# Reordering one layer's softmax attention and another layer's gated recurrence inside a megakernel

### What is the reference?

```python
# first attention (layer 0): 32 query heads of 64, 8 key/value heads, causal, rotary embedding
q = (x @ Wq.T + bq).reshape(B, S, NUM_HEADS, HEAD_DIM).transpose(0, 2, 1, 3)
k = (x @ Wk.T + bk).reshape(B, S, NUM_KV, HEAD_DIM).transpose(0, 2, 1, 3)
v = (x @ Wv.T + bv).reshape(B, S, NUM_KV, HEAD_DIM).transpose(0, 2, 1, 3)
q = apply_rope(q)
k = apply_rope(k)
scores = jnp.einsum('bkgsd,bktd->bkgst', qg, k) * SCALE
scores = scores * key_weights.reshape(1, NUM_KV, GROUP, 1, 1)
scores = jnp.where(causal, scores, -jnp.inf)
a = jax.nn.softmax(scores, axis=-1)
o = jnp.einsum('bkgst,bktd->bkgsd', a, v)
...
return o @ Wo.T + bo

# second attention (layer 1): a gated linear recurrence over 320 channels
h = jax.nn.silu(jnp.einsum('bld,rd->blr', x, w1) + b1)
...
r = jax.nn.sigmoid(jnp.einsum('bld,ed->ble', x, wa) + ba)
i = jax.nn.sigmoid(jnp.einsum('bld,ed->ble', x, wx) + bx)
log_a = -C_RGLRU * r * jax.nn.softplus(lam)
a = jnp.exp(log_a)
mult = jnp.sqrt(jnp.maximum(1.0 - jnp.exp(2.0 * log_a), 0.0))
b = mult * (i * x)
_, h = jax.lax.associative_scan(combine, (a, b), axis=1)
...
return jnp.einsum('bld,dr->bld', h, w2) + b2
```

### What was edited?

Deeper lags and other slots in the first attention, gates by halves in the second.

First attention: the first group's weights are loaded during the stage before, and later ones in two parts. The transpose of a unit follows its score by three units instead of two and the weighing by four instead of three. The raw queries have two buffers. The first key and query rotations are made by halves, all on VectorE, with swaps by halves, and the start list puts a query half between the key halves. Projections and output products sit in other slots. In the last group, the products of query pairs 0 and 1 run in slots 12 to 15, those of pair 2 before the last transpose, and those of pair 3 at the end, the latter two adding up in the same banks.

Second attention: the gates of half 0 are made between the two convolutions, the gate matrices are taken one after the other instead of alternately, ScalarE's exponentials and roots follow by halves, the product of gate and convolution moves from GpSimd to VectorE, and each chunk's scan follows its own root and releases its own output matmul.

```diff
+    l0_weights = ExitStack()
+    wkvq = l0_weights.enter_context(nc.sbuf_tensor("wkvq", [P, 512 + 1024], F32))
+    w_early, w_late = sem("w_kv_q0_q1"), sem("w_q2_q3")
+    EARLY = 1024
...
+                sp.dma_start(wkvq[:, 0:EARLY], io["w_l0a"][0][:, 0:EARLY]).then_inc(w_early, 16)
+                sp.dma_start(wkvq[:, EARLY:1536], io["w_l0a"][0][:, EARLY:1536]).then_inc(w_late, 16)
...
-            START = ("k0", "k1", "q00", "q01", "v0", "v1", "q10", "q11")
-            SLOT = {0: "v1", 2: "q20", 3: "q21", 6: "q30", 7: "q31", 9: "k0", 10: "k1", 11: "q00", 12: "q01",
-                    13: "v0", 14: "q10", 15: "q11"}
-            WO_SLOT = {1: 0, 4: 1, 5: 2, 8: 3}
-            NEXT = (9, 10, 11, 12, 13, 14, 15)
+            START = ("k0", "q00", "k1", "q01", "v0", "v1", "q10", "q11")
+            SLOT = {0: "v0", 1: "v1", 2: "q20", 3: "q21", 6: "q30", 7: "q31", 8: "q00", 9: "q01", 10: "k0", 11: "k1",
+                    14: "q10", 15: "q11"}
+            NEXT = (8, 9, 10, 11, 14, 15)
+            LAST_PART = {12: 0, 13: 1, 14: 2, 15: 3}
+
+            def wo_slot(c, u):
+                return ({4: 0, 5: 1, 12: 2, 13: 3} if c < LAST else {4: 0, 5: 1, 8: 2, 9: 3}).get(u) if c else None
...
+                swap(0, "k", slice(0, HALF), 0, s["swap_k_first"])
+                swap(0, 0, slice(0, HALF), 0, s["swap_q_first"])
+                swap(0, "k", slice(HALF, NT), 1)
+                swap(0, 0, slice(HALF, NT), 1)
+                swap(0, 1)
                 load_wo(0)
...
+                    if c < LAST:
+                        load_early(c + 1)
                     swap(c, 2)
                     swap(c, 3)
                     if c < LAST:
-                        load_kvq(c + 1)
+                        load_late(c + 1)
+                        swap(c + 1, 0)
+                        swap(c + 1, "k")
                         if c:
                             load_wo(c)
...
                         g = c * NU + u
+                        if g >= 5:
+                            o_evac(g - 5)
+                        if g >= 3:
+                            pt_evac(g - 3)
                         exps(g)
                         if slot_item(c, u):
                             evac(*slot_item(c, u))
-                        if u in (1, 6):
-                            piece_act(act, l + 1, 2 * c + u // 6, u // 6)
-                        if g >= 2:
-                            pt_evac(g - 2)
-                        if g >= 3:
-                            o_evac(g - 3)
-                pt_evac(ALL - 2)
-                o_evac(ALL - 3)
-                pt_evac(ALL - 1)
+                        if u in (1, 5):
+                            piece_act(act, l + 1, 2 * c + u // 5, u // 5)
+                for g in (ALL - 3, ALL - 2, ALL - 1):
...
+                def rope_first(h, what, step):
+                    columns, k = slice(h * HALF, (h + 1) * HALF), what == "k"
+                    a, b = (t[:, 0:HALF] if k else t[:, HALF:NT] for t in (t1, t2))
+                    if step == 0:
+                        dve.wait_ge(s["proj_evac"], order[0, "k%d" % h if k else "q0%d" % h] + 1)
+                        need(dve, s["rope_done"], 2 * h)
+                        src = kraw[:, columns] if k else qraw[:, 0, columns]
+                        dstep.mark(dve.tensor_tensor(heads(a, 2), heads(src, 2), cos2, ALU.mult))
+                    elif step == 1:
+                        if h == 0:
+                            dve.wait_ge(s["swap_k_first"] if k else s["swap_q_first"], 64)
+                        else:
+                            dve.wait_ge(s["swap_k"] if k else swap_q(0), 64)
+                        src = kswap[:, columns] if k else qswap[:, 0, columns]
+                        dstep.mark(dve.tensor_tensor(heads(b, 2), heads(src, 2), sin2, ALU.mult))
+                    else:
+                        dstep.wait()
+                        out = kr[:, 0, 2 * h:2 * h + 2, :].rearrange("p b t -> p (b t)") if k else qr[:, 0, columns]
+                        dve.tensor_tensor(out, a, b, ALU.add).then_inc(s["rope_done"], 1)
...
+                for h, what, step in ((0, "k", 0), (0, 0, 0), (0, "k", 1), (0, "k", 2), (0, 0, 1), (0, 0, 2),
+                                      (1, "k", 0), (1, 0, 0)):
+                    rope_first(h, what, step)
                 for c in range(L0_PAIRS):
                     for u in range(NU):
                         g = c * NU + u
                         max_rows(g)
                         if g >= 1:
                             recip(g - 1)
-                        if g >= 2:
-                            pt_evac(g - 2)
-                        if u in WO_SLOT and c:
-                            wo_add(c - 1, WO_SLOT[u], ps_p[:, :])
-                        if u in (0, 4, 8):
+                        if g >= 3:
+                            pt_evac(g - 3)
+                        if g == 0:
+                            for what, step in (("k", 1), ("k", 2), (0, 1), (0, 2)):
+                                rope_first(1, what, step)
...
                         g = c * NU + u
                         score(g)
-                        if g >= 2:
-                            turn(g - 2)
+                        if g >= 3:
+                            turn(g - 3)
                         if slot_item(c, u):
                             item(*slot_item(c, u))
-                        if c and u in WO_SLOT:
-                            pe.wait_ge(*emptied[c - 1, WO_SLOT[u]])
-                            out_part(c - 1, WO_SLOT[u], ps_p[:, :])
-                        if g >= 3:
-                            weigh(g - 3)
+                        if wo_slot(c, u) is not None:
+                            j = wo_slot(c, u)
+                            if j == 0:
+                                pe.wait_ge(s["w_wo"], 16 * c)
+                            if j % 2 == 0:
+                                pe.wait_ge(s["o_evac"], NU * c - 2 + j)
+                            pe.wait_ge(*emptied[c - 1, j])
+                            out_part(c - 1, j, ps_p[:, :])
+                        if c == LAST and u in LAST_PART:
+                            j = LAST_PART[u]
+                            if j == 0:
+                                pe.wait_ge(s["w_wo"], 16 * c + 16)
+                            if j % 2 == 0:
+                                pe.wait_ge(s["o_evac"], NU * c + 6 + j)
+                            pe.wait_ge(*emptied[c, j])
+                            out_part(c, j, ps_p[:, :], (0, 1))
+                        if g >= 4:
+                            weigh(g - 4)
+                rest = [ps_s[:, j // 2, 512 * (j % 2):512 * (j % 2) + 512] for j in range(4)]
+                turn(ALL - 3)
+                weigh(ALL - 4)
                 turn(ALL - 2)
                 weigh(ALL - 3)
+                pe.wait_ge(s["exp_done"], ALL)
+                pe.wait_ge(s["o_evac"], ALL - 4)
+                for j in range(4):
+                    pe.matmul(rest[j], wo[:, 2, j % 2 * P:j % 2 * P + P],
+                              oT[:, (LAST * L0_GROUP + 2) % OT, j // 2 * HALF:j // 2 * HALF + HALF], start=True, stop=False)
                 turn(ALL - 1)
                 weigh(ALL - 2)
-                weigh(ALL - 1)
-                pe.wait_ge(s["exp_done"], ALL)
                 for j in range(4):
-                    out_part(LAST, j, ps_s[:, j // 2, 512 * (j % 2):512 * (j % 2) + 512])
-
+                    if j == 2:
+                        weigh(ALL - 1)
+                    if j % 2 == 0:
+                        pe.wait_ge(s["o_evac"], ALL - 2 + j)
+                    pe.matmul(rest[j], wo[:, 3, j % 2 * P:j % 2 * P + P],
+                              oT[:, (LAST * L0_GROUP + 3) % OT, j // 2 * HALF:j // 2 * HALF + HALF],
+                              start=False, stop=True).then_inc(s["wo_done"], 1)
...
-                for h in range(2):
-                    pool.wait_ge(s["evac"], G_GATE + 6 * (h + 1))
-                    for f in range(RC):
-                        n = rows[f]
-                        ins = pool.tensor_tensor(inp[0:n, f, h512(h)], inp[0:n, f, h512(h)], conv[0:n, f, h512(h)], ALU.mult)
-                        if f == RC - 2:
-                            pstep.link(ins)
-                    ins.then_inc(s["ix_ready"], 1)
-                    pool.wait_ge(s["ix_ready"], h + 1)
...
+                def convolved(h, f):
+                    g, n = G_CONV[h] + f, rows[f]
+                    act.wait_ge(s["done"], g + 1)
+                    act.activation(conv[0:n, f, h512(h)], ps[0:n, g % 8, :], ACT.Identity,
+                                   bias=vec("convb", f)[0:n, :]).then_inc(s["evac"], 1)
+
+                def gates(h, j):
+                    dst, b = ((rec, "ba"), (inp, "bx"))[j]
                     for f in range(RC):
-                        g, n = G_CONV + 3 * h + f, rows[f]
```

(124 more changed lines are left out.)

158 lines of the change are left out of this document (82 added, 76 removed).

### Where does the old version spend its time?

One profiled execution on the slowest core, in us unless ns is written; L12 is line 12 of the kernel. 1 busy time (PEld: TensorE's weight loads), 2 busy tenths in 40 slices (PEclk: granted clock), 3 DMA queues, 4 the chain that ended last, 5 costly groups with the idle time before them and its releaser, 6 DMA issues. The chain is left out here.

```text
span 1456.6 us, 16756 instructions
## 1 busy us (share of the span) xinstructions
PE 1161.7 (80%) x5816; PEld 845.7 (58%) x5816; DVE 962.4 (66%) x1940; ACT 593.0 (41%) x1405; POOL 571.9 (39%) x461
## 2 busy tenths in 40 slices
PE   0177998999879888997569991899999976269997
PEld 0044555555547666332468880788888862148876
DVE  7756777777747887680533343788888886973345
ACT  2145556556646444414214431333333325333243
POOL 4336566565614651352032225444444430124520
PEclk9988999999988999899659995999999997679999
DMA  1121121121111101200334433111100000011101
GB/s 66 47 54 41 45 54 45 27 80 30 30 30 29 44 18 33 94 0 0 115 110 149 158 109 94 41 30 30 30 30 30 18 1 36 0 31 51 52 23 61
DMA packets 28979, 71.65 MB, mean 49 GB/s; under 512 B 4960, under 2 KB 14688, under 8 KB 26080
## 3 DMA queue, kind: packets, MB, share of 16 engines
q1 hardware_dynamic: 26320, 65.34, 14.5%
q0 software_dynamic: 1536, 4.20, 1.0%
q10 hardware_dynamic: 1040, 1.05, 0.2%
HBM read 55.89 MB, written 4.19 MB: 41 GB/s over the span
## 5 line engine op out<-in xcount | busy, mean ns | idle before, releaser
L175 POOL TENSOR_TENSOR sums<-scans 128x512 f32<-128x512 f32 x64 | 86.1, 1345 | 327.2 <-DVE scans L158 191.2
L504 ACT ACTIVATE probs<-ps_s,stats 128x256 f32<-128x256 f32 (+1 forms) x256 | 104.3, 419 | 102.3 <-DVE stats L571 102.3
L665 PE MATMUL ps_p<-xin,wkvq 128*128 128x512 f32 x148 | 75.1, 632 | 70.0 <-DMA wkvq<-w_l0a_dram 70.0
L450 POOL TENSOR_TENSOR probs<-probs,stats 128x512 f32<-128x512 f32 x64 | 67.5, 1055 | 127.7 <-DVE stats L577 127.7
L195 DVE RECIPROCAL sums<-sums 128x256 f32<-128x256 f32 x64 | 112.1, 1751 | 1.8
L571 DVE CUSTOM_DVE_ANT_0 ps_s<-ps_s,mask 128x256 f32<-128x256 f32 (+1 forms) x256 | 83.5, 387 | 23.6 <-PE ps_s L691 23.6
L180 POOL TENSOR_TENSOR sums<-sums,terms 128x512 f32<-128x512 f32 x64 | 86.7, 1355 | 4.4
L665 PEld LDWEIGHTS ps_p<-xin,wkvq 128*128 128x128 f32 x148 | 27.2, 204 | 90.6 <-DMA wkvq<-w_l0a_dram 66.9
L839 POOL TENSOR_TENSOR L3hid<-L3hid,L3sig 128x1024 f32<-128x1024 f32 x17 | 46.1, 2718 | 74.4 <-DVE L3hid L958 37.8
L1723 PE MATMUL K_ps_kvp<-K_wqkv_hi,K_xin_hi 128*128 128x256 f32 x256 | 74.8, 292 | 0.0
L1723 PE MATMUL K_ps_kvp<-K_wqkv_hi,K_xin_lo 128*128 128x256 f32 x256 | 72.2, 282 | 0.0
(11 more groups left out here) (377 smaller groups left out, 3529.5 us busy)
## 6 DMA issues: line engine op xcount, KB each, us to landing
E_fc<-l_fc_dram SPq DMA_DIRECT2D x16, 1024.0 KB, 6.4
qswap<-qraw SPq DMA_DIRECT2D x64, 128.0 KB, 2.3
K_wqkv<-l_wqkv_dram SPq DMA_DIRECT2D x16, 384.0 KB, 3.3
L3wgu<-L_w_dram SPq DMA_DIRECT2D x17, 256.0 KB, 2.6
L0wgu<-L_w_dram SPq DMA_DIRECT2D x14, 256.0 KB, 2.6
wkvq<-w_l0a_dram SPq DMA_DIRECT2D x4, 768.0 KB, 4.4
L3wdn<-L_w_dram SPq DMA_DIRECT2D x17, 128.0 KB, 2.1
wo<-w_l0a_dram SPq DMA_DIRECT2D x4, 512.0 KB, 4.0
```

The costliest lines, as they stand in the source:

```text
L175: pstep.mark(pool.tensor_tensor(sums[:, k, :, :], scans[:, k, :, 0, :], scans[:, k, :, 1, :], ALU.add))
L450: pool.tensor_tensor(p1, p1, rs[:, 0:2].unsqueeze(2).to_broadcast([P, 2, T]), ALU.mult)
L504: ins = act.activation(dst[:, i % 2, :], src[:, i % 2, :], ACT.Exp, bias=stats[:, g % 4, 4 + i:5 + i], scale=-1.0, accum_out=stats[:, g % ...
L665: ins = pe.matmul(ps[:, :], w[:, k, :], xin[:, k, h * HALF:(h + 1) * HALF], start=(k == 0), stop=(k == CH - 1))
```

### How fast was the old version?

| | value |
|---|---|
| time, median of 3 | 1459.97 us (1459.81 to 1460.58) |
| profiled execution | 1458.6 us, span 1456.6 us |
| first attention, from its first projection to its last addition | 66.9 to 427.5 us of the span |
| second attention, from its first product to its last addition | 585.4 to 714.0 us of the span |
| TensorE busy over the span | 1161.7 us (80%) |
| VectorE, ScalarE, GpSimd busy | 962.4 (66%), 593.0 (41%), 571.9 (39%) us |

### What happened to the run time?

Run time went down by 3.5%.

The changed kernel takes 1407.64 us (median of 4, 1406.09 to 1409.82) against 1459.89 us of the kernel before (median of 4). The ratio is 0.965 with a 95% interval of 0.9633 to 0.9667, so the change is 3.5% faster, by 52 us.

What follows compares the result with a forecast made beforehand. The prediction held that both touched stages wait on chains, not on work. Savings of 15 (second attention) + 5 (start) + 15 (middle) + 7 (end) = 42 us gave 1418 us, with 1398 to 1437 us to hold 8 times in 10.

Steps and rivals of the forecast that it cites:

- Second attention, 15 us off: Second attention's end: half 0's chain runs under the second convolution, tail 16 us instead of 32, about 1 us extra wait.
- Start of the first attention, 5 us: First attention's start: earlier weights save about 1.5 us, halved rotation and second query buffer about 3.5 us.
- Middle, 15 us: First attention's middle: one more unit of lag hides a little under half of TensorE's 33.5 us idle time, 15 us.
- The pool from which the middle was taken: First attention's middle: TensorE idle for 33.5 us in 300 us, mostly at transposes waiting for normalising and copies.
- End, 7 us: First attention's end: of 32 output matmul instructions after the last weighing only 8 stay, net 7 us.
- The way to no gain: First attention: an in-order engine stalls 0.7 us per unit, eating 45 us, ending at 1463 us; slower by over 0.2%: 0.03.

### Why was the forecast right in direction and range, and which term was too small?

The forecast was 1418 us, 42 us faster; measured were 1407.6 us, 52 us faster (ratio 0.965, 0.9633 to 0.9667). **The main cause of the outcome:** two chains of waits were taken apart. In the second attention one half's exponentials, roots and scans now run under the other half's convolution; put alone into the kernel before, this gave 16.9 us. In the first attention one more unit of lag ahead of transposes and weighing, and a second buffer for the raw queries (the queries as copied out of PSUM, before their rotation), keep TensorE fed; taken back together they cost 18.5 us of its 34 us. The rest is the earlier start (5.1 us, seen in the traces but not tried by itself), the output products moved out of the end (6.0 us) and a few us of smaller moves. Losses given here from runs with a part taken back are each known to about 4 us.

Term by term:

- *Second attention, 15 us off, with a tail of 16 us behind the last gate instead of 32 us and 1 us more of waiting between convolution and gates.* Right, slightly small. The tail is 13.5 us instead of 31.5 us, the gates end 1.0 us later in the stage, and the stage alone gives 16.9 us.
- *Start of the first attention, 5 us: 1.5 us for the weights, 3.5 us for the halved rotation and the second buffer.* Right in size. The first projection came 1.6 us, the first score 5.1 us and the first transpose 4.7 us earlier. The second buffer has no part in the first score: with a single one it still stood at 80.9 us (80.8 us changed, 85.9 us before). Its part shows at the next score, that of unit 2, which with a single buffer fell back from 85.8 us to 90.6 us (90.5 us before). The halved rotation was not tried by itself, and the first score varied from 80.7 to 82.2 us among the runs that kept the new start.
- *Middle, 15 us, from the lag hiding a little under half of 33.5 us of TensorE's idle time.* This is the term that was mis-sized. The first attention shrank by 35.7 us in the traces; less 5.1 us for the start and 6.0 us for the end it leaves 24.6 us. The price set on the lag was nearly right: with the lags of before the changed kernel lost 12.4 us. What the sum left out of the middle is the second raw query buffer, which it counted only within the 3.5 us at the start: with a single one, and the next group's key ahead of its query, the kernel lost 10.1 us. In the trace 4.8 us of that stand at the score of unit 2 (ScalarE waited 7.8 us for the buffer, with the first exponentials behind it, and TensorE 8.1 us for these); the rest came later, where over 48 units ScalarE stood another 17.2 us at the buffer and TensorE 12.9 us behind it for the projections' bank. Lag and buffer taken back together cost 18.5 us. Of the remaining 6 us, about 3.6 us went when the rotation and the recurrence's steps were put back to their old units (uncertain, 0 to 8 us); the other slots and the weights loaded in two parts were not isolated. The wait of 3.1 us for the second group's weights in the old trace is gone in the new one.
- *The pool from which the middle was taken was too small too.* The forecast took idle time from 100 us on. The units before that, and work done at the lower clock, belonged to it: over the first 16 units TensorE's busy time fell from 64.0 to 55.8 us, an estimated 3.3 us of that by work that now stands elsewhere (half a value projection, and the transposes and weighing of one unit), while the granted clock rose from 0.84 to 0.95 (a mean over stretches at 1.0, which is 2.4 GHz, and at 0.5, which is 1.2 GHz). These 16 units gave 17.1 us. Before, TensorE stood idle for 3 to 5 us three times there (5.0 us up to 97.1 us, 4.4 us up to 117.1 us and 3.2 us up to 134.8 us), and the transposes behind the first two gaps took 0.42 us each instead of 0.27 us.
- *End, 7 us.* Right within 1 us: with the end put back the kernel lost 6.0 us.
- *The way to no gain, an in-order engine that stalls in every unit.* It did not happen, but its price was well seen: moving the rotation of three queries per group one unit forward, onto the units in which VectorE has the scan and quotient steps of the next stage's recurrence, cost 29.3 us in the changed kernel. With these steps back in their old units too, it cost 3.6 us.

A theory that fell on the way: that what had held the kernel were VectorE's waits for swapped queries (the DMA copies with exchanged partitions that the rotation reads). Putting just the new units for rotation and recurrence into the kernel before cut these waits from 22.5 to 9.7 us and gained nothing (1.0000, 0.9982 to 1.0017).

### What carries over to other kernels?

When several engines pass units of work in a ring, look for two kinds of slack separately: the lag between dependent steps on the in-order engine, and the number of buffers between them; each gave 10 to 12 us here where the other was already in place, and the trace names which is short (waits at the consumer, or waits to write the buffer). Add up an in-order engine's work per unit, not per stage: three sine products per group, of 1.2 us each, put with the GpSimd products that go with them into units that already held scans and quotients, cost 29.3 us here, more than the deeper lag and the second buffer together had brought (18.5 us). When idle time of TensorE is counted as the sum to win, add the busy time at the lower clock just behind the gaps.

### What did the runs show of the hardware?

VectorE and GpSimd hold each other up. In the changed kernel with the rotation of three queries per group moved one unit forward, a scan of 128x256 elements that took 0.68 us elsewhere in the same trace took 2.83 us: it started at 252.07 us, 0.1 us behind a 128x1024 product of GpSimd that ended at 254.37 us, and ended 0.5 us behind it. The sine product of 128x1024 elements (1.23 us at its shortest in the kernel before) took 2.75 us at 207.21 us against GpSimd's product from 206.52 to 208.88 us:

```profile
206.52 2.36 POOL L471 TENSOR_TENSOR t<-qraw,rope 128x1024 f32<-128x1024 f32 x1
207.21 2.75 DVE L603 TENSOR_TENSOR t<-qswap,rope 128x1024 f32<-128x1024 f32 x1 [1.90 <-DMA qswap<-qraw]
```

The Trainium skill's "SBUF — State Buffer" (SBUF: two separate sides) calls the port pair that both use "an exclusive lock, not a bandwidth split", taken for a whole instruction by whichever starts first of a GpSimd operation that reads SBUF and a VectorE operation with two SBUF inputs. By that rule the scan waits for the product's end and then runs its own 0.68 us; the trace agrees within 0.2 us, and for the sine product with its 1.23 us likewise.
